# Gated linear attention with a ternary feed-forward: the rounding of the weights moved partly from VectorE to ScalarE, and the attention loop reordered

**Profile.** One profiled execution on the slowest core, in us unless ns is written; L12 is line 12 of the kernel. 1 busy time (PEld: TensorE's weight loads), 2 busy tenths in 40 slices (PEclk: granted clock), 3 DMA queues, 4 the chain that ended last, 5 costly groups with the idle time before them and its releaser, 6 DMA issues.

```text
span 1090.0 us, 16795 instructions; the slowest of 8 cores (1084.4 to 1090.0 us)
## 1 busy us (share of the span) xinstructions
PE 890.6 (82%) x4448; PEld 407.9 (37%) x4500; DVE 836.7 (77%) x1535; ACT 490.5 (45%) x870; POOL 191.3 (18%) x196
## 2 busy tenths in 40 slices
PE   2994877777777586868427899999999999999996
PEld 0442433333333333333213344444444444444442
DVE  0045659889897999999625888888898888888883
ACT  0334876556653454545212445434543454345441
POOL 4000232423342242433201000000000000000000
PEclk9997989877878998988668899999999999999999
DMA  9999475877766363631751323432344334312323
GB/s 134 148 270 318 151 152 169 202 201 189 214 202 134 111 136 107 136 107 29 139 167 31 75 65 91 97 79 68 87 98 93 71 88 97 73 49 54 68 62 94
DMA packets 162860, 132.37 MB, mean 121 GB/s; under 512 B 129616, under 2 KB 141008, under 8 KB 162640
## 3 DMA queue, kind: packets, MB, share of 16 engines
q1 hardware_dynamic: 129488, 116.09, 38.8%
q0 software_dynamic: 33280, 15.21, 12.5%
HBM read 112.92 MB, written 12.58 MB: 115 GB/s over the span
## 4 chain that ended last, share of the span: by engine, by line
PE 54%; DVE 15%; issue 13%; DMA 13%; ACT 3%; DVEq 1%; POOL 1%; SPq 0%; ACTq 0%; POOLq 0%
PE pt L587 20%; PE ps L578 20%; DMA stg<-w1t 6%; PE ps L448 5%; PE ps L568 5%; DMA xT<-xdm 4%; DVE below L932 3%; DVE work L889 2%; DMA xT<-od 2%; PE ps L458 1%; DVE work L857 1%; DVE work L882 1%; DVE tern L935 1%; DVE work L834 1%; ACT stg L707 1%
## 5 line engine op out<-in xcount | busy, mean ns | idle before, releaser
L578 PE MATMUL ps<-tern,xT 128*128 128x512 fp8e4 x1024 | 231.0, 385 | 18.4 <-DMA xT<-xT 13.1
L578 PEld LDWEIGHTS ps<-tern,xT 128*128 128x128 bf16 x1024 | 101.1, 99 | 143.9 <-issue 26.8
L421 POOL TENSOR_TENSOR work<-work,stg 128x1024 f32<-128x1024 f32 x16 | 38.0, 2373 | 453.1 <-DVE work L1016 453.1
L587 PE MATMUL pt<-tern,vt 128*128 128x512 fp8e4 x512 | 111.8, 379 | 0.0
L448 PE MATMUL ps<-xT,wts 128*128 128x512 bf16 (+1 forms) x310 | 102.0, 492 | 9.3 <-DVE work L864 6.0
L1034 DVE SCALAR_TENSOR_TENSOR vt<-ps,scp,stg 128x512 f32<-128x512 f32 x128 | 89.7, 741 | 17.7 <-PE ps L578 17.5
L935 DVE SCALAR_TENSOR_TENSOR tern<-stg,scp,below 128x1024 fp8e4<-128x1024 f32 x64 | 97.2, 1518 | 7.0 <-DVE below L932 0.5
L434 PE MATMUL ps<-tern,xT 128*128 128x512 bf16 x283 | 66.4, 397 | 20.0 <-DMA xT<-xdm 17.2
L746 ACT ACTIVATE vt<-vt 128x1024 f32<-128x1024 f32 x64 | 66.0, 1053 | 31.9 <-DVE vt L1034 31.8
L903 DVE TENSOR_REDUCE wmp<-stg 128x1 f32<-128x1024 f32 x20 | 24.4, 1220 | 70.4 <-DMA stg<-w1t 70.3
L1040 DVE TENSOR_REDUCE sct<-vt 128x1 f32<-128x1024 f32 x64 | 77.4, 1212 | 1.2 <-ACT vt L746 1.2
(11 more groups left out here) (129 smaller groups left out, 1471.4 us busy)
## 6 DMA issues: line engine op xcount, KB each, us to landing
stg<-w1t SPq DMA_DIRECT2D x64, 512.0 KB, 7.2
stg<-w2t SPq DMA_DIRECT2D x64, 512.0 KB, 4.5
wts<-xtm SPq DMA_DIRECT2D x16, 512.0 KB, 3.5
xT<-xdm POOLq DMA_DIRECT2D x4, 1024.0 KB, 34.6
od<-work SPq DMA_DIRECT2D x32, 128.0 KB, 4.1
xT<-od SPq DMA_DIRECT2D x16, 256.0 KB, 3.1
out<-work SPq DMA_DIRECT2D x8, 512.0 KB, 2.9
out<-stg SPq DMA_DIRECT2D x8, 512.0 KB, 2.9
```

What stands on the lines that cost most here:

```text
L578: mm = pe.matmul(ps[s % 4][:, 0:512], N1T[t % 2][:, c * 128:(c + 1) * 128], tern[:, c * 4096 + s * 512:c * 4096 + (s + 1) * 512], start=(c ...
L587: mm = pe.matmul(ps_z[half], N2F[t % 2][bb][:, c2 % 8 * 128:(c2 % 8 + 1) * 128], tern[:, 32768 + c2 * 1024 + half * 512:32768 + c2 * 1024 ...
```

**Timings so far.**

| | before |
|---|---|
| time, median of 3 runs | 1095.12 us (1094.16 to 1096.33) |
| the profiled execution, its own time | 1091.54 us |
| its span, slowest core | 1090.0 us |
| spans of the 8 cores | 1084.4 to 1090.0 us |
| busy TensorE / VectorE / ScalarE / GpSimd | 890.6 / 836.7 / 490.5 / 191.3 us |
| mean granted TensorE clock, slowest core | 0.914 |

**Task.**

```python
def _L0_attn_ref(x, Wq, Wk, Wv, Wg, Wo):          # H, DK, DV = 8, 128, 128
    q = _l2norm((x @ Wq).reshape(Bb, Tt, H, DK))
    k = _l2norm((x @ Wk).reshape(Bb, Tt, H, DK))
    v = (x @ Wv).reshape(Bb, Tt, H, DV)
    alpha = jax.nn.sigmoid(x @ Wg).reshape(Bb, Tt, H, DK)
    def step(S, qkva):
        q_t, k_t, v_t, a_t = qkva
        S = a_t[..., None] * S + k_t[..., None] * v_t[:, :, None, :]
        return (S, jnp.einsum('bhkv,bhk->bhv', S, q_t))
    ...
    return o @ Wo
def weight_quant(w):
    scale = 1.0 / jnp.clip(jnp.mean(jnp.abs(w)), 1e-05)
    q = jnp.clip(jnp.round(w * scale), -1.0, 1.0) / scale
def bitlinear(x, w, b):
    return jnp.einsum('bsd,fd->bsf', act_quant(rmsnorm(x)), weight_quant(w)) + b

x = _layernorm(x + attn(x))                       # x is 4 x 4096 x 1024
x = _layernorm(x + bitlinear(gelu(bitlinear(x, w1, b1)), w2, b2))   # w1: 4096 x 1024
```

**Patch.**

- Rounding: ScalarE multiplies a piece by the reciprocal of the mean and writes it as int32 into the same buffer (the conversion rounds); VectorE clips the integers to -1 and 1 and writes fp8. The two comparisons on VectorE are gone.
- Schedule of the pieces: sums of absolute values take three pieces in a unit at first, then one or two; the last of each group of two or three goes to VectorE (15 pieces), the others stay on ScalarE (29). Rounding starts at unit 4 instead of 6, with one or two pieces in a unit up to unit 20, then two or three.
- TensorE: the gate product stands first in a unit, the transposition of the keys behind the scores, and the next unit's keys ahead of the state products.
- VectorE: the scan stands behind the query clamp, ahead of the state sums. ScalarE: decays and the gate's logarithm stand ahead of the copy of the turned keys.

```diff
@@ -101,7 +101,7 @@
 
         m_pa, m_pv, m_red, m_bc, m_lim, m_sc = (sem("m_pa"), sem("m_pv"), sem("m_red"), sem("m_bc"),
                                                 sem("m_lim"), sem("m_sc"))
-        t_lt, t_ok, cst_ok = sem("t_lt"), sem("t_ok"), sem("cst_ok")
+        t_rd, t_ok, cst_ok = sem("t_rd"), sem("t_ok"), sem("cst_ok")
 
         a_mm, a_ev, a_sq, a_var, a_sd, a_y = (sem("a_mm"), sem("a_ev"), sem("a_sq"),
                                               sem("a_var"), sem("a_sd"), sem("a_y"))
@@ -160,13 +160,26 @@
         MAGIC = 12582912.0
 
 
-        MV, F1, F2 = 20, 4, 20
+        MV, F1, F2 = 20, 2, 21
+
+        def mean_count(u):
+            return 0 if u < -2 or u >= F2 else 3 if u < F1 + 2 else 2 - u % 2
+
+        def tern_count(u):
+            return 0 if u < F1 + 2 else 1 + u % 2 if u < F2 else 3 if u < F2 + 2 else 2
+
+        MEANS = {u: MV + sum(mean_count(i) for i in range(-2, u)) for u in range(-3, NU)}
+        TERNS = {u: sum(tern_count(i) for i in range(-2, u)) for u in range(-3, NU)}
 
         def mean_pieces(u):
-            return [MV + 2 * (u + 2) + k for k in range(2)] if -2 <= u < F2 else []
+            return [i for i in range(MEANS[u], MEANS[u] + mean_count(u)) if i < 64]
 
         def tern_pieces(u):
-            return [2 * (u - F1 - 2) + k for k in range(2)] if F1 + 2 <= u < F1 + 34 else []
+            return [i for i in range(TERNS[u], TERNS[u] + tern_count(u)) if i < 64]
+
+
+        MEAN_V = list(range(MV)) + [mean_pieces(u)[-1] for u in range(-2, NU) if len(mean_pieces(u)) > 1]
+        MEAN_A = [i for i in range(64) if i not in MEAN_V]
 
 
         ORDER_L = [("mean", i) for i in range(MV)]
@@ -238,10 +251,10 @@
                     before, b = ORDER_L[k - 6]
                     if before == "tern":
                         sp.wait_ge(t_ok, b + 1)
-                    elif b < MV:
-                        sp.wait_ge(m_pv, b + 1)
+                    elif b in MEAN_V:
+                        sp.wait_ge(m_pv, MEAN_V.index(b) + 1)
                     else:
-                        sp.wait_ge(m_pa, b - MV + 1)
+                        sp.wait_ge(m_pa, MEAN_A.index(b) + 1)
                 if i < 32:
                     sp.dma_start(out=buf, in_=w1c[:, i // 4, (i % 4) * 1024:(i % 4 + 1) * 1024]).then_inc(done, 16)
                 else:
@@ -535,17 +548,18 @@
             pe.wait_ge(cst_ok, 7)
             pe.wait_ge(v_ev, 2 * NTA)
             for u in range(-2, NU):
-                if u >= 0:
-                    turn_keys(u)
                 if u + 2 < NU:
                     gate(u + 2)
                 if u >= 0 and has_q(u):
                     scores(u)
                     query_norm(u)
                 if u >= 0:
+                    turn_keys(u)
+                if 0 <= u + 1 < NU:
+                    key(u + 1)
+                if u >= 0:
                     key_value(u)
                 if 0 <= u + 1 < NU:
-                    key(u + 1)
                     if has_q(u + 1):
                         query(u + 1)
                     key_norm(u + 1)
@@ -706,21 +720,36 @@
                 act.wait_ge(done, n)
                 act.activation(buf, buf, AF.Abs, bias=0.0, scale=1.0, accum_out=wmp[:, i:i + 1]).then_inc(m_pa)
 
+            def scale_w(i):
+
+                wi = i // 32
+                buf, done, n = staged("tern", i)
+                act.wait_ge(done, n)
+                if i % 32 == 0:
+                    act.wait_ge(m_sc, 2 * wi + 2)
+                act.activation(buf.bitcast(I32), buf, AF.Copy, bias=0.0, scale=scp[:, 20 + wi:21 + wi]).then_inc(t_rd)
+
             act.wait_ge(cst_ok, 9)
             for u in range(-2, NU):
-                if u >= 0:
-                    key_turned(u)
+                jobs = tern_pieces(u)
                 if 0 <= u + 1 < NU:
                     decays(u + 1)
                     pair_decay(u + 1)
-                if u >= 0 and has_q(u):
-                    query_rnorm(u)
                 if u + 2 < NU:
                     gate_log(u + 2)
+                if jobs:
+                    scale_w(jobs[0])
+                if u >= 0:
+                    key_turned(u)
+                    if has_q(u):
+                        query_rnorm(u)
                 if 0 <= u + 1 < NU:
                     key_square(u + 1)
                 for i in mean_pieces(u):
-                    mean_a(i)
+                    if i in MEAN_A:
+                        mean_a(i)
+                for i in jobs[1:]:
+                    scale_w(i)
                 if 0 <= u + 1 < NU:
                     if has_q(u + 1):
                         query_square(u + 1)
@@ -903,9 +932,8 @@
                 v.tensor_reduce(wmp[:, i:i + 1], buf, AX.X, ALU.add, apply_absolute_value=True).then_inc(m_pv)
 
             def mean_sum(wi):
-                if wi == 0:
-                    v.wait_ge(m_pv, MV)
-                v.wait_ge(m_pa, 32 - MV if wi == 0 else 64 - MV)
+                v.wait_ge(m_pv, sum(i < 32 * wi + 32 for i in MEAN_V))
+                v.wait_ge(m_pa, sum(i < 32 * wi + 32 for i in MEAN_A))
                 v.tensor_reduce(wmp[:, 64 + wi:65 + wi], wmp[:, 32 * wi:32 * wi + 32], AX.X, ALU.add).then_inc(m_red)
 
             def limits(wi):
@@ -915,33 +943,20 @@
                                 ALU.max).then_inc(m_lim)
                 v.wait_ge(m_lim, wi + 1)
                 v.tensor_scalar(scp[:, 2 + wi:3 + wi], scp[:, wi:wi + 1], 1.0 / 127.0, None, ALU.mult).then_inc(m_sc)
-                v.tensor_scalar(scp[:, 20 + 2 * wi:21 + 2 * wi], scp[:, wi:wi + 1], -0.5, None,
-                                ALU.mult).then_inc(m_sc)
-                v.tensor_scalar(scp[:, 21 + 2 * wi:22 + 2 * wi], scp[:, wi:wi + 1], 0.5, None,
-                                ALU.mult).then_inc(m_sc)
-
-            def round3(i):
-
-                wi = i // 32
-                buf, done, n = staged("tern", i)
-                v.wait_ge(done, n)
-                if i % 32 == 0:
-                    v.wait_ge(m_sc, 3 * wi + 3)
-                if i >= 2:
-                    v.wait_ge(t_ok, i - 1)
-                v.tensor_scalar(below[:, (i % 2) * 1024:(i % 2 + 1) * 1024], buf, scp[:, 20 + 2 * wi:21 + 2 * wi],
-                                None, ALU.is_lt).then_inc(t_lt)
-                v.wait_ge(t_lt, i + 1)
-                v.scalar_tensor_tensor(tern[:, i * 1024:(i + 1) * 1024], buf, scp[:, 21 + 2 * wi:22 + 2 * wi],
-                                       below[:, (i % 2) * 1024:(i % 2 + 1) * 1024], ALU.is_gt, ALU.subtract,
-                                       saturate=False).then_inc(t_ok)
+                v.reciprocal(scp[:, 20 + wi:21 + wi], scp[:, wi:wi + 1]).then_inc(m_sc)
+
+            def clip(i):
+                buf, _, _ = staged("tern", i)
+                v.wait_ge(t_rd, i + 1)
+                v.tensor_scalar(tern[:, i * 1024:(i + 1) * 1024], buf.bitcast(I32), 1.0, -1.0, ALU.min,
+                                ALU.max, saturate=False).then_inc(t_ok)
 
             for i in range(MV):
                 mean_v(i)
             v.wait_ge(cst_ok, 9)
             v.wait_ge(ld_const, 48)
             for u in range(-2, NU):
-                jobs = tern_pieces(u)
+                jobs = tern_pieces(u - 1)[-1:] + tern_pieces(u)[:-1]
                 if u == F1 or u == F2:
                     mean_sum(0 if u == F1 else 1)
                 if u == F1 + 1 or u == F2 + 1:
@@ -949,8 +964,10 @@
                 if u >= 0 and has_q(u):
                     score_mask(u)
                     query_clamp(u)
-                if jobs:
-                    round3(jobs[0])
+                if u + 2 < NU:
+                    scan(u + 2)
+                for i in jobs[0:1]:
+                    clip(i)
                 if u >= 0:
                     state_sums(u)
                 if 0 <= u + 1 < NU:
@@ -959,12 +976,15 @@
                     if has_q(u + 1):
                         query_decay(u + 1)
                     key_clamp(u + 1)
-                if u + 2 < NU:
-                    scan(u + 2)
                 if u >= 0 and has_q(u):
                     out_scale(u)
-                if jobs:
-                    round3(jobs[1])
+                for i in jobs[1:]:
+                    clip(i)
+                for i in mean_pieces(u):
+                    if i in MEAN_V:
+                        mean_v(i)
+            for i in tern_pieces(NU - 1)[-1:]:
+                clip(i)
 
 
             def zcol(t, k):
```

**Predicted.** VectorE was taken to set the loop's pace, other chains bounding the gain: 1.8 us less in 32 rounding units, 58 us, minus 8 us for sums and stalls, gave 50 us less, 1045 us, range 1020 to 1072 us.

**Outcome.** Faster: a run takes 1.6% less time than it did.

| | before | changed |
|---|---|---|
| time, median | 1094.99 us | 1077.99 us |
| ratio, 95% interval | | 0.984 (0.982 to 0.9859) |
| span of the profiled execution, slowest core | 1090.0 us | 1077.2 us |
| busy TensorE / VectorE / ScalarE / GpSimd | 890.6 / 836.7 / 490.5 / 191.3 us | 888.3 / 750.3 / 539.9 / 152.8 us |

The account below looks back on a forecast made before the run.

Parts of the forecast that it names:

- VectorE set the pace of the loop: Attention loop, late part: VectorE busy 168.58 of 178 us, TensorE 127.05, ScalarE 82.34, so VectorE was taken as the limit.
- worth about 50 us: Attention loop: 58 us saved over 32 rounding units, less 8 us for early absolute sums and in-order queue stalls.
- 9.8 had been forecast from 11.6: Full unit with rounding: 11.6 us to about 9.8 us; VectorE would need about 8.2 us, units without rounding took 8.7 us.
- The clip was put at 1.0 us: VectorE's int32-to-fp8 clip: between 900 ns and somewhat below 1518 ns, about 1.0 us each, 64 us for 64 clips.
- not by 72: VectorE's net relief, about 72 us: 154.8 us removed, 64 us of clips and 18 us of absolute sums added.
- room for 64 scalings: ScalarE in the loop: gets 64 scalings, gives up 15 sums, and was said to have room, busy 82.34 of 178 us.
- The reordering was counted as neutral: TensorE's order: next keys hide the copy of the turned keys, but only queries remain to hide state decays; no net effect.
- The rival that was named: Early scan and ScalarE's scaling cause waits, 2 us in each of 40 units, clip 1.5 us: about 1105 us; slower 0.08.
- The rival's other half, the early scan: On VectorE: the earlier scan holds it until ScalarE has the gate's logarithm; part of the 2 us in 40 units.

**Why the forecast had the direction and missed the size.**

**The main cause.** The forecast was 1045 us, 50 us less; measured were 1077.99 us, 17 us less. With the new rounding and its schedule of the pieces alone, all old orders kept, the kernel took 0.9606 of the time before (43 us less); with the whole change 0.984 (17 us less). The 26 us between them are lost in ScalarE's queue: the scaling of a piece, about 1.1 us, stands in front of the copy of the turned keys, the copy releases the state products on TensorE, these the state sums on VectorE, and those, through the key and query decays and the key clamp, the next unit's gate product. With that one call moved behind the copy, and nothing else of the change touched, the kernel took 0.9608 (1050.0 us). ScalarE is not busier or less busy by it (539.9 and 540.5 us in the whole execution); only the order differs.

The place can be read in ScalarE's timeline (start, length, line and tile). First the changed kernel, then the one with the scaling moved; L651 and L654 are the gate's logarithm, L730 the scaling, L699 the copy:

```profile
414.12 0.60 ACT L651 ACTIVATE work<-ps 128x512 f32<-128x512 f32 x1 [1.79 <-PE ps L461]
414.81 0.63 ACT L654 ACTIVATE work<-work 128x512 f32<-128x512 f32 x1
415.35 1.13 ACT L730 ACTIVATE stg<-stg,scp 128x1024 int32<-128x1024 f32 x1
416.39 0.58 ACT L699 ACTIVATE work<-pt 128x512 bf16<-128x512 bf16 x1
```

```profile
407.68 0.58 ACT L651 ACTIVATE work<-ps 128x512 f32<-128x512 f32 x1
408.35 0.63 ACT L654 ACTIVATE work<-work 128x512 f32<-128x512 f32 x1
408.89 0.58 ACT L699 ACTIVATE work<-pt 128x512 bf16<-128x512 bf16 x1
```

From the start of the logarithm to that of the copy it is 416.39 - 414.12 = 2.27 us against 408.89 - 407.68 = 1.21 us, so 1.06 us. In this unit of the changed kernel TensorE reaches the state products early, since the next keys are those of a prefix (256 columns), and stands idle until the copy is done (L532 is the state product):

```profile
417.32 0.38 PE L532 MATMUL ps<-work 128*128 128x128 bf16 x4 [1.07 <-ACT work L699]
```

That is 1.07 us, about the length of the scaling. Over the loop such waits were 30.1 us in 27 times, and 2.9 us with the scaling moved; the difference, 27.2 us, is near the 25 us by which the two kernels differ (0.984 less 0.9608, of 1092.58 us). Two of the 27, of 4.02 and 5.95 us, hold a wait of the scaling for its piece (3.09 and 5.30 us). On core 1, where the scaling waited 0.4 us in all, the waits fell from 22.7 to 3.2 us, and that core's span from 1065.9 to 1042.8 us: 23 us are lost there with hardly a wait for data, by the operation's own length.

**Point by point.**

- That VectorE set the pace of the loop, and that taking work from it is worth about 50 us, was right. It was busy 168.58 of 178 us in the late loop and is busy 120.85 now; the rounding alone gave 43 us. The steps of a full unit then were 9.4 to 9.8 us inside a head of the late loop (the query clamps at 417.03, 426.81, 436.49, 445.84 us; in other heads 9.4 to 11.6 us, once 16.3 us), where 9.8 had been forecast from 11.6. The forecast had set 9.8 between VectorE's load and the present unit without a sum for it, so that it came so close is in part luck. What of the 43 us comes from the schedule of the pieces was not tried apart.
- The clip was put at 1.0 us, by the 900 and 1518 ns of the operations it replaced. It took 702 ns in the mean, and VectorE's busy time fell by 86.4 us and not by 72. This term was put too high, and it hardly mattered: with the rounding alone VectorE was busy 106.18 of 135 us at 345 to 480 us, so its load of a unit is below the unit's length.
- ScalarE was judged by its busy time (82.34 of 178 us) to have room for 64 scalings wherever they stand. That step failed. The room was there, since with the scaling behind the copy the kernel keeps the gain; but a half-idle engine can still delay what stands behind an operation in its in-order queue, here by 1.06 us in the unit read above. ScalarE's largest idle time was at another place in the unit, in front of the square of the queries, where it waited for the query decay (64.0 us in the changed kernel), and not where the scaling had been put.
  The Trainium skill, "Perfetto Trace Analysis", section "Identifying the Most-Contended Engine", takes the share of busy time of VectorE, ScalarE and GpSimd as a fair measure and has the busiest engine optimized first. For the choice of VectorE the trace agrees (43 us). The landing place on ScalarE, worth some 26 us, was read from the order of its queue.
- The reordering was counted as neutral. That step failed with the one before: with ScalarE's scaling in it, it cost 26 us, which is most of the miss of the sum (forecast 1045, rounding alone about 1051, the change 1078). Without that one call it is neutral: 0.9608 against 0.9606.
- The rival that was named had ScalarE's scaling ahead of the turned keys, with a wait for the piece. The place was right, the mechanism only in small part: the waits of the scaling for its data are 8.4 us in two times on the slowest core and 0.4 to 4.8 us on the others, over the whole loop, where 2 us in each of 40 units had been named. Mostly it is the operation's own length that counts. The rival's other half, the early scan, costs nothing: with the scan put back the kernel took 0.9829 (0.9805 to 0.9852).

**TensorE's order and ScalarE's order hold together.** With ScalarE's new order kept and TensorE's old one put back, the kernel took 1100.82 us, 1.0058 of the time before, and the state products waited 93.0 us for the copy of the keys. With TensorE's new order on the rounding alone and ScalarE's old order, it took 1.0 (0.999 to 1.0011), and ScalarE waited 117.1 us for the transposition. So TensorE's new order on the old one of ScalarE loses the rounding's 43 us, and ScalarE's new order on TensorE's old one loses 23 us more than the change does; both together, with the scaling out of the way, lose nothing. Early transposition with the state products behind the next keys, ScalarE's new order and the scaling ahead of the copy took 0.9844 (0.9778 to 0.9909), as the change. It differs from the kernel of 1.0058 by the next keys ahead of the state products and by the scan, which costs nothing, so those keys are what hides the copy: about 23 us.

**The clock is lower too.** At 345 to 480 us the granted clock was 0.85 in the changed kernel and 0.92 with the scaling moved. The gate product stands behind TensorE's wait for the key clamp, and in some units it runs near the lower of the clock's two levels, 1.2 and 2.4 GHz: its eight matmuls took 3.16 us in one unit of the changed kernel, at a granted clock of 0.57, and 1.89 us in another, at 1.00. The low clock is not needed for a loss of that size: the kernel with the early transposition, ScalarE's new order and the scaling ahead of the copy lost as much (0.9844) at 0.91 in that stretch. What share of the 25 us comes from the clock and what from the wait was not separated; that both change with the scaling's place is shown by the run that moved nothing else.

**What stays open.** The new orders on the old rounding took 1.0157 (1.0139 to 1.0174), without any scaling on ScalarE. VectorE was busy 117.01 of 135 us there at 345 to 480 us (128.13 before) and the granted clock was 0.81 (0.89 before); which of the moves costs that 17 us was not tried apart.

**What to carry to other kernels.**

When work goes from a saturated engine to one that is half idle, ask at which place of its queue it lands: here an operation of 1.1 us ahead of something that another engine waits for cost some 0.7 us in each of 36 units (25 us), and nothing one place later. A place to try first is the largest idle time on that engine (not tried here), and after the move test each order change by itself, since two that depend on each other can each look bad alone. A pace-setting engine that is relieved by 86 us gives only as much as the next ring (a closed chain of waits across engines) allows, here 43 us, so read that ring from a stretch in which the engine is already idle, and re-read it with the new operations in it.

**What the runs showed of the hardware.**

The clip, one source, int32 to fp8, was faster than expected: 670 ns in the median for 1024 elements a partition, where a sum of absolute values over a tile of that size took 1215 ns.

```profile
L951 DVE TENSOR_SCALAR tern<-stg x64: 666/670/1531, 161.0 to 524.7; 128x1024 fp8e4<-128x1024 int32 x64
```

The Trainium skill, "VectorE: DVE Perf Modes", section "What auto-detection actually checks", has an instruction take the mode 2x_2P if a single source and the destination are in SBUF with outer sizes that are even or equal. The trace is in line with that, with a fast clip though the output is fp8; that this mode is the cause is not shown.

The same clip was mostly slow where it started beside GpSimd. In the kernel with the rounding alone it took 875 ns in the mean, against 702 ns in the changed kernel. Of the 57 rows of clips in the timeline of the former, 24 are longer than 0.8 us for one clip, and 18 of these start while an operation of GpSimd runs; of the other 33 it is 4. In the changed kernel 60 of 62 rows are short and none starts beside GpSimd. The clip of one unit with the rounding alone, and GpSimd beside it:

```profile
443.77 1.36 DVE L950 TENSOR_SCALAR tern<-stg 128x1024 fp8e4<-128x1024 int32 x1
```

```profile
443.55 1.04 POOL L385 TENSOR_TENSOR work<-work 128x512 bf16<-128x512 f32 x1 [6.40 <-ACT work L691]
444.55 1.49 POOL L410 TENSOR_TENSOR work<-vt,work 128x512 bf16<-128x512 bf16 x1
```

GpSimd's first operation ends at 444.59 us and the clip at 445.13, 0.54 us later. This fits an exclusive turn and not a shared rate, as the Trainium skill has it in "SBUF — State Buffer", section "SBUF: two separate sides"; it was not isolated by a run of its own. GpSimd's own work differs too: the scaling of the values (128x512) took 1399 ns in the mean before, 1287 ns with the rounding alone and 1064 ns in the changed kernel; that the clip is what holds it up is not shown. What either costs in time was not separated: the rounding alone, with the slower clips and values, is as fast as the changed kernel with its scaling moved (0.9606 and 0.9608), but these two differ in all their orders.

ScalarE's scaling took 1137 ns. By the Trainium skill, "ScalarE: Activation LUTs", section "What ACT_TABLE_LOAD costs", an estimate is 186 + 93 + 0.833 x 1024 = 1132 ns for an activation with one operand of a value per partition; the trace agrees.
